# Two node stages of a graph network rebuilt as pipelines over tiles of 128 nodes

### What does this kernel compute?

```python
h = jnp.maximum(_layernorm(x, axis=-1), 0.0)           # node stage before layer 0
#   in _L0_gnn_ref(h, ...):
xs = s @ W1_s / np.sqrt(MUL0)                          # table that the edges gather
xv = jnp.einsum('nmc,mk->nkc', v, W1_v) / np.sqrt(MUL1)
...                                                    # edges; agg = segment_sum(msg, dst)
out_s = agg_s @ W2_s / np.sqrt(96.0) + s @ Wsc_s / np.sqrt(MUL0)
out_v = (agg_v and v through W2_v, Wsc_v, likewise)
scalars, gates = silu(out_s[:, :64]), silu(out_s[:, 64:96])
feats = [scalars, out_v * gates]
x = x + h + feats
h = jnp.maximum(_layernorm(x, axis=-1), 0.0)           # node stage before layer 1
#   in _L1_gnn_ref(h, ...):
s_n, v_n = _equiv_layernorm(s, v, gamma_s, beta_s, gamma_v)
msg_s = (s_n @ Ws_src)[src] + (s_n @ Ws_dst)[dst]      # two tables, src and dst; vectors likewise
...                                                    # edges, softmax by destination, sums
x = x + (h + ...)
```

### Which lines change?

`setup_steps` and `node_phase(0)` become one block, `node0`; `layer0_update` and `node_phase(1)` become another, `between`. The input is read in seven chunks of seven tiles. Mean and variance come from `bn_stats` and `bn_aggr` tile by tile; the layer norm with its ReLU is one ScalarE instruction a tile, with a bias and a scale for each partition. In `node0` the statistics run two chunks ahead of the matmuls; the sums' tile `agg0` is zeroed by GpSimd, no longer by VectorE. In `between` the gate and the first statistics follow the update's matmuls by chunks; one square root over all 49 variances joins the first pipeline to the second, which takes ReLU, second norm, turning, product and output. The residual's addition there goes to GpSimd. The weights of both later products are loaded and scaled in `node0`; gamma is folded into the weights, and beta becomes a row added to the product (one more matmul in `node0`). Tables are stored by chunks of seven tiles. The host hands x over with its vector part ordered by component. Steering tables that nothing read are gone. The core of the diff:

```diff
-def setup_steps(k):
...
-def node_phase(k, layer):
...
-def layer0_update(k):
...
+def node0(k):
+
+    nc, a, W = k.nc, k.a, WINDOWS
+    C = 7
+    NCH = W // C
+    assert NCH * C == W
+    cols, T = 352, 3
+    run = lambda c: slice(c * C, (c + 1) * C)
...
+                for c in range(NCH):
+                    sp.dma_start(k.resid[:, run(c), :], rows(a["x"], c)).then_inc(s_load[c], 16)
...
+                pool.memset(k.agg0[:, :, :], 0.0).then_inc(s_zero, 1)
...
+                for w in range(W + 1):
+                    if w < W:
+                        turn(w)
+                    if w == 1:
+                        pe.wait_ge(s_ready, 1)
+                    if w > 0:
+                        product(w - 1)
...
+                def root(c):
+                    act.wait_ge(s_std_in, c + 1)
+                    act.activation(std[:, run(c)], var[:, run(c)], ACT.Sqrt).then_inc(s_std_out, 1)
+
+                def relu(w):
+                    act.wait_ge(s_scale, w // C + 1)
+                    act.activation(feat[:, w, :], k.resid[:, w, :], ACT.Relu, bias=nmr[:, w:w + 1],
+                                   scale=rstd[:, w:w + 1]).then_inc(s_feat, 1)
+
+                def evacuate(w):
+                    t = w % T
+                    act.wait_ge(s_turn, w + 1)
+                    wait(act, s_prod, w - T + 1)
+                    act.copy(turned[:, t, 0:P], turn_ps[t][:, 0:P]).then_inc(s_turned, 1)
+                    act.copy(turned[0:D - P, t, P:2 * P], turn_ps[t][0:D - P, P:2 * P]).then_inc(s_turned, 1)
+
+                root(0)
+                for w in range(C):
+                    relu(w)
+                root(1)
+                for w in range(W):
+                    evacuate(w)
+                    if w + C < W:
+                        relu(w + C)
+                    if w % C == 5 and w // C + 2 < NCH:
+                        root(w // C + 2)
+
+            @block.vector
+            def _(dve):
+                link = Chain(dve, s_chain)
+
+                def stats(c, ws):
+                    dve.wait_ge(s_load[c], 16)
+                    for w in ws:
+                        link.note(dve.bn_stats(st[:, w, :], k.resid[:, w, :]))
+                    link.settle()
+                    for w in ws:
+                        link.note(dve.bn_aggr(mv[:, w, :], st[:, w, :]))
+
+                def variance(c):
+                    link.settle()
+                    dve.tensor_scalar(var[:, run(c)], mv[:, run(c), 1:2].rearrange("p j a -> p (j a)"), EPS, None,
+                                      ALU.add).then_inc(s_std_in, 1)
+
+                def scale(c):
+                    dve.wait_ge(s_std_out, c + 1)
+                    link(dve.reciprocal(rstd[:, run(c)], std[:, run(c)]))
+                    dve.scalar_tensor_tensor(nmr[:, run(c)], mv[:, run(c), 0:1].rearrange("p j a -> p (j a)"), -1.0,
+                                             rstd[:, run(c)], ALU.mult, ALU.mult).then_inc(s_scale, 1)
+
+                def residual(c):
+                    dve.wait_ge(s_feat, (c + 1) * C)
+                    link(dve.tensor_tensor(k.resid[:, run(c), :], k.resid[:, run(c), :], feat[:, run(c), :], ALU.add))
+
+                def emit(w):
+                    c = w // C
+                    dve.wait_ge(s_prod, w + 1)
+                    wait(dve, s_store[c % 2], 32 * (c // 2))
+                    dve.tensor_copy(outb[:, w % (2 * C), :], prod_ps[w % T][:, 0:cols]).then_inc(s_out, 1)
+
...
+                def fold_scales():
+
+                    dve.wait_ge(s_shift, 1)
+                    link.note(dve.tensor_copy(k.shift[:, :], shift_ps[:, 0:2 * D]))
+                    link.note(dve.tensor_scalar(k.wt_e[:, 0, :], k.wt_e[:, 0, :], k.gam[:, 0:1], None, ALU.mult))
+                    link(dve.tensor_scalar(k.wt_e[0:V0, 1, :], k.wt_e[0:V0, 1, :], k.gam[0:V0, 1:2], None, ALU.mult))
+
+                dve.wait_ge(s_iota, 5)
+                link(dve.tensor_scalar(k.ident[:, :], k.iota[:, :], pid[:, 0:1], None, ALU.is_equal))
+                groups_of_steps()
+                stats(0, range(C))
+                variance(0)
+                stats(1, range(C, 2 * C))
+                scale(0)
+                variance(1)
+                scale_weights()
+                scale(1)
+                rows_of_steps()
+                for w in range(W):
+                    c, q = w // C, w % C
+                    if c + 2 < NCH and q < 4:
+                        lo = (c + 2) * C + 2 * q
+                        stats(c + 2, range(lo, min(lo + 2, (c + 3) * C)))
+                        if q == 3:
+                            variance(c + 2)
+                    emit(w)
+                    if q == C - 1:
+                        if c + 2 < NCH:
+                            scale(c + 2)
+                        residual(c)
+                        if c == 2:
+                            scale_later()
+                fold_scales()
...
+def between(k):
+
+
+
+    nc, a, W = k.nc, k.a, WINDOWS
+    C = 7
+    NCH = W // C
+    cols, T, LEAD = 2 * D, 2, 3
+    run = lambda c: slice(c * C, (c + 1) * C)
+    with ExitStack() as ctx:
...
+                for c in range(NCH):
+                    pool.wait_ge(s_feat, (c + 1) * C)
+                    pool.tensor_tensor(k.resid[:, run(c), :], k.resid[:, run(c), :], agg[:, run(c), 0:D], ALU.add).then_inc(s_add, 1)
...
+            @block.sync
+            def _(sp):
+                for c in range(NCH):
+                    sp.dma_start(own[:, run(c), :], rows(k.selfc, c)).then_inc(s_own[c], 16)
+                for c in range(NCH):
+                    sp.wait_ge(s_out_e, (c + 1) * C)
+                    sp.dma_start(rows(k.table_src, c), agg[:, run(c), 0:D]).then_inc(s_store, 16)
+                    sp.dma_start(rows(k.table_dst, c), agg[:, run(c), D:2 * D]).then_inc(s_store, 16)
+                sp.wait_ge(s_store, 32 * NCH)
+
...
+                for w in range(W + 1):
+                    if w < W:
+                        turn(w)
+                    if w > 0:
+                        product(w - 1)
+                for w in range(W + 1):
+                    if w < W:
+                        turn_e(w)
+                    if w > 0:
+                        product_e(w - 1)
+
+            @block.scalar
+            def _(act):
+                def evacuate(w):
+                    act.wait_ge(s_turn, w + 1)
+                    wait(act, s_prod, w - T + 1)
+                    act.copy(turned[:, w % T, :], turn_ps[w % T][:, 0:AGG0]).then_inc(s_turned, 1)
+
+                def silu(c):
+                    act.wait_ge(s_out, (c + 1) * C)
+                    wait(act, s_gated, c - 1)
+                    act.activation(sil[:, c % 2, :, :], own[:, run(c), 0:96], ACT.Silu).then_inc(s_sil, 1)
+
+                def relu(w):
+                    act.activation(agg[:, w, 0:D], k.resid[:, w, :], ACT.Relu, bias=nmr[:, w:w + 1],
+                                   scale=rstd[:, w:w + 1]).then_inc(s_feat, 1)
+
+                def root(c):
+                    act.wait_ge(s_std_e_in, c + 1)
+                    act.activation(std_e[:, :, run(c)], var_e[:, :, run(c)], ACT.Sqrt).then_inc(s_std_e_out, 1)
+
+                def evacuate_e(w):
+                    t = w % T
+                    act.wait_ge(s_turn_e, w + 1)
+                    wait(act, s_prod_e, w - T + 1)
+                    act.copy(turned_e[:, t, 0:P], turn_e_ps[t][:, 0:P]).then_inc(s_turned_e, 1)
+                    act.copy(turned_e[0:D - P, t, P:2 * P], turn_e_ps[t][0:D - P, P:2 * P]).then_inc(s_turned_e, 1)
+
+                for w in range(W):
+                    evacuate(w)
+                    if w % C == 1 and w > C:
+                        silu(w // C - 1)
+                silu(NCH - 1)
+                act.wait_ge(s_std_in, 1)
+                act.activation(std[:, :], var[:, :], ACT.Sqrt).then_inc(s_std_out, 1)
+                act.wait_ge(s_scale, 1)
+                for w in range(2 * C):
+                    relu(w)
+                root(0)
+                for w in range(2 * C, 2 * C + LEAD):
+                    relu(w)
+                for w in range(W):
+                    evacuate_e(w)
+                    if w + 2 * C + LEAD < W:
+                        relu(w + 2 * C + LEAD)
+                    if w % C == 1 and w // C + 1 < NCH:
+                        root(w // C + 1)
+
+            @block.vector
+            def _(dve):
+                link = Chain(dve, s_chain)
+                flat = lambda ap: ap.rearrange("p j a -> p (j a)")
+
+                def add(w):
+                    dve.wait_ge(s_prod, w + 1)
+                    dve.wait_ge(s_own[w // C], 16)
+                    dve.tensor_tensor(own[:, w, :], own[:, w, :], prod_ps[w % T][:, 0:192], ALU.add).then_inc(s_out, 1)
+
+                def gate(c):
+                    dve.wait_ge(s_sil, c + 1)
+                    s, v = k.resid[:, run(c), 0:S0], k.resid[:, run(c), S0:D]
```

(190 more changed lines are left out.)

391 lines of the change are left out of this document (135 added, 256 removed).

### What did one profiled run look like?

One profiled execution on the slowest core, in us unless ns is written; L12 is line 12 of the kernel. 1 busy time (PEld: TensorE's weight loads), 2 busy tenths in 40 slices (PEclk: granted clock), 3 DMA queues, 4 the chain that ended last, 5 costly groups with the idle time before them and its releaser, 6 DMA issues. The chain is left out here.

```text
span 4436.1 us, 116920 instructions
## 1 busy us (share of the span) xinstructions
PE 3920.2 (88%) x25972; PEld 3165.2 (71%) x25973; DVE 3685.0 (83%) x8916; ACT 3028.6 (68%) x10041; POOL 2800.8 (63%) x2878
## 2 busy tenths in 40 slices
PE   0899999999998265999999999999999999948999
PEld 0466666666666234888888888888888888837886
DVE  7388888888885755999999999999999999977773
ACT  0377777777774113888888888888888888836661
POOL 0477777777771016777777777777777777705660
PEclk9899999999999677999999999999999999979995
DMA  1333333222331023343334333333333333327761
GB/s 42 108 72 71 72 71 71 69 69 68 70 70 40 21 72 76 107 110 105 109 106 109 106 110 106 109 107 108 106 109 106 108 107 108 104 76 212 216 194 36
DMA packets 492591, 425.43 MB, mean 96 GB/s; under 512 B 263635, under 2 KB 397950, under 8 KB 492286
## 3 DMA queue, kind: packets, MB, share of 16 engines
q0 software_dynamic: 119808, 204.63, 18.3%
q1 hardware_dynamic: 371774, 219.04, 17.4%
q10 hardware_dynamic: 832, 0.09, 0.0%
HBM read 330.98 MB, written 92.43 MB: 95 GB/s over the span
## 5 line engine op out<-in xcount | busy, mean ns | idle before, releaser
L664 POOL DMA_INDIRECT e_rows<-table,e_src x832 | 855.1, 1028 | 299.4 <-issue 204.6
L1025 POOL DMA_INDIRECT e_msg<-table_src,e_ends x832 | 853.6, 1026 | 284.8 <-issue 264.7
L1035 POOL DMA_INDIRECT e_far<-table_dst,e_ends x832 | 827.9, 995 | 253.5 <-issue 252.0
L1068 PE MATMUL psum<-ident,e_q 128*128 128x128 f32 (+1 forms) x4992 | 707.0, 278 | 118.0 <-ACT e_t L1185 89.3
L1185 ACT COPY e_t<-psum 128x512 f32<-128x512 f32 (+1 forms) x1248 | 688.9, 588 | 152.7 <-PE psum L1068 151.1
L1068 PEld LDWEIGHTS psum<-ident,e_q 128*128 128x128 f32 (+1 forms) x4992 | 554.6, 140 | 284.5 <-ACT e_t L1185 239.2
L711 PE MATMUL psum<-e_msg,e_sel 128*128 128x384 f32 x2048 | 704.0, 486 | 1.5 <-DVE agg L817 1.5
L711 PEld LDWEIGHTS psum<-e_msg,e_sel 128*128 128x128 f32 x2048 | 381.9, 190 | 208.0 <-DVE e_msg L809 2.7
L701 PE MATMUL psum<-e_fc,e_hid 65*128 65x192 f32 x2048 | 405.3, 341 | 0.0
L701 PEld LDWEIGHTS psum<-e_fc,e_hid 65*128 65x128 f32 x2048 | 329.3, 191 | 99.5 <-issue 99.3
L754 ACT ACTIVATE e_msg<-e_wsv,e_sh 128x64 f32<-128x64 f32 x1536 | 391.5, 336 | 3.3 <-DVE e_wsv L795 3.3
(11 more groups left out here) (232 smaller groups left out, 9337.3 us busy)
## 6 DMA issues: line engine op xcount, KB each, us to landing
values<-e_outv SPq DMA_DIRECT2D x208, 320.0 KB
s_value<-values SPq DMA_DIRECT2D x208, 320.0 KB, 3.4
e_rows<-table,e_src POOLq DMA_INDIRECT x832
e_rbf<-in_ea_q SPq DMA_DIRECT2D x208, 64.0 KB
e_msg<-table_src,e_ends POOLq DMA_INDIRECT x832
e_far<-table_dst,e_ends POOLq DMA_INDIRECT x832
e_embed<-in_ea_h SPq DMA_DIRECT2D x256, 40.0 KB
e_y<-in_ea_g SPq DMA_DIRECT2D x208, 36.0 KB
```

What stands on the lines that cost most here:

```text
L664: pool.indirect_dma_start(out=rows[:, par, lane, :], out_offset=None, in_=k.table0[:, :], in_offset=bass.IndirectOffsetOnAxis(ap=src[:, pa ...
L1025: pool.indirect_dma_start(out=msg[:, par, lane, :], out_offset=None, in_=k.table_src[:, :], in_offset=bass.IndirectOffsetOnAxis(ap=ends[:, ...
L1035: pool.indirect_dma_start(out=far[:, slot, lane, :], out_offset=None, in_=k.table_dst[:, :], in_offset=bass.IndirectOffsetOnAxis(ap=ends[: ...
L1068: ins = pe.transpose(turn_ps[bank][0:m, lane * P:(lane + 1) * P], src[:, lane, lo:lo + m], k.ident[:, :])
```

### How long did it take before?

| what | value |
|---|---|
| time, median of 3 executions | 4430.32 us (4428.71 to 4434.79) |
| the profiled execution: time / span | 4437.91 us / 4436.1 us |
| mean granted TensorE clock | 0.952 of full speed |
| busy over the span: PE, PEld, DVE, ACT, POOL | 3920.2, 3165.2, 3685.0, 3028.6, 2800.8 us |

### What was predicted before the run?

The prediction took both node stages to be bound by VectorE first and TensorE after, one behind the other. Its terms, 62 + 11 - 12 + 100 - 20 = 141 us of gain, led to 4288 us, between 4254 and 4320.

### Faster or slower?

Faster: a run takes 2.7% less time than it did.

| | before | after |
|---|---|---|
| time, median of 4 | 4432.56 us (4428.71 to 4438.39) | 4311.69 us (4304.46 to 4319.85) |
| ratio, 95% interval | | 0.9727 [0.9701, 0.9753] |
| span of the profiled execution | 4436.1 us | 4303.2 us |
| mean granted clock | 0.952 | 0.959 |

The kernel became faster by 120.9 us by the medians, 132.9 us by the two profiled spans. Columns: stretch, its length, busy us (instructions) of PE, PEld, DVE, ACT, POOL, then PEclk, DMA share, GB/s.

The account below looks back on a forecast made before the run.

Parts of the forecast that it names:

- the change overlaps the norms with them: Both node stages: VectorE's norms run beside TensorE's matmuls instead of ahead of them; with the weights term, 141 us in sum.
- First stage: Before layer 0: matmul loop starts at 30 us, takes 76, last store 6; 112 us against 174, a gain of 62.
- Update loop: Update matmuls: VectorE's gate, in lumps of 5.6 us against two PSUM buffers, stalls TensorE; 72 us against 60, loss 12.
- Between the loops: Between update and second loop: last gate, root, ReLUs and first norms remain, 25 us of 125.5; a gain of 100.
- Second loop with its store: Second node stage: VectorE takes 1.8 us a tile for 35 tiles, then TensorE 1.42; 89 us against 69.5, loss 20.
- Weights: Ahead of the update: the 12.6 us wait for weights goes, a gain of 11 us.
- The edge stages: The edge stages, outside the two node stages: no change.

### Why was the prediction right in size, and wrong in its reason?

The prediction said: faster, 4288 us, within 4254 to 4320. Measured: 4311.69 us, 120.9 us below the kernel before, where 141 had been summed (which gives 4289, not 4288). The first stage below is the set-up and the norm with its matmul loop before layer 0; the second is the update's matmul loop, the gates and norms between the loops, and the second matmul loop.

**Main cause.** Before, TensorE idled until 102.5 us at the start, while VectorE made six passes over all 49 tiles, and for 118.2 us between the two loops of the second stage, of which VectorE was busy for 111. After, it starts at 28.8 us, and the gap is 18.6 us. The prediction put this down to overlap ("the change overlaps the norms with them", the matmuls). That step credits overlap with too much: with the new instructions in full, but all norms and gates outside the matmul loops, the kernel took 4354.7 us against 4434.9 before, so 80.2 of the 120.9 us come without overlap. They come from preparation that is shorter or earlier. TensorE's first loop starts at 52.8 us instead of 102.5; 22.7 us of this are VectorE's earlier start on the statistics, at 23.2 us instead of 45.9 (x is loaded from 1.3 us on, not from 25.7), and 27.0 us the shorter way from there to the first turn (statistics in one pass, ReLU and scaling on ScalarE). The gap between the loops is 95.9 us instead of 118.2, and weights loaded ahead take away 14 us before the update. Overlap adds about 41 us (120.9 - 80.2), because part of what it hides it gives back in the loops: by the two traces it hides 24.0 us ahead of the first loop and 77.3 between the loops, and makes the update loop 25.2 and the second loop 19.6 us longer (36.4 in a second trace of the changed kernel). What overlap would have been worth with the old, longer passes was not run.

**First stage, forecast 112 us, measured 113.2 and, in a second trace of the same kernel, 108.1.** The forecast let TensorE start once the first chunk's norm and the steering tables were there, at an estimated 30 us. It started at 28.8, but that they agree is luck: the tables came at 35.5 us and did not hold the first turn. What held it was VectorE's first instruction there on loaded data, a shift over 208 columns, which took 15.90 us beside GpSimd's 16.10 us zeroing of the sums' tile. So the zeroing, moved off VectorE, where it had taken 16.06 us, cost VectorE nearly as much as before. With the zeroing cut into later pieces the shift took 0.27 us, the first turn came at 13.2 us and the stage ended at 102.0. The Trainium skill, page "SBUF — State Buffer", section "Who interferes with whom", says that VectorE in a two-port mode and GpSimd take turns on one port pair, whoever comes second waiting for the whole instruction; the 15.90 us of the shift, which started 0.3 us behind the zeroing, and the 0.27 us without it agree. The two traces of the changed kernel differ in how long the first loop's matmuls ran at half rate, with 1.38 us for a pair of 352 columns instead of 0.76: until about 50 us in the one and 36 in the other.

**Update loop, forecast 72 us, measured 91.4.** This is the term that was mis-sized. Its base was misread, too: the loop before took 67.7 us, not 60, since the stretch was cut before its end; so the loss is 24 us, not 12. The mechanism was named: VectorE's gate comes in lumps, against two PSUM banks for TensorE's products. The lumps were shorter than forecast, 4.6 us against 5.6; the price was not only the stop, 16.4 us in all, but also what followed: after a stop of 2.48 us six matmuls took 2.07 us instead of 1.14. With four banks and the same work on VectorE the loop took 66.9 us at a granted clock of 1.00 (0.90 with two), and the kernel 4284.7 us. The Trainium skill, page "TensorE: Matmul & The Clock Gate", section "A second HAM failure mode: psum-queue depth-cycling", tells of a bf16 kernel in which short idles between groups of matmuls make the engine alternate between its two rates; these rows, of fp32 matmuls, agree.

**Between the loops, forecast 25 us, measured 18.6.** The forecast counted the time to the first output, the measurement ends at the first turn; and the stretch before was 118.2 us, not the 125.5 of the forecast, for the same cut. In the sum the cut cancels: update loop and gap, 185.9 us together before, were to become 97 and became 110.0. The last gate, the one root, fourteen ReLUs and the first scalings fill the gap as forecast.

**Second loop with its store, forecast 89 us, measured 91.4 and, in a second trace of the same kernel, 108.** The forecast made this loop VectorE's, at 1.8 us a tile of small instructions. Their sizes were right, 216 and 241 ns for the two statistics against 208 and 243, but they are not what lengthens the loop, so the close number is luck. What does is TensorE's rate. In the second trace the clock was at 0.50 at the start and, after GpSimd's additions to the residual, again for the last 30 us of the loop. Without these seven additions the clock, once up, stayed up, TensorE no longer waited for VectorE's output, and the scaling beside them fell from 478 to 306 ns. The loop still took 84 us, as the clock rose late; so the additions explain the falls, as far as one trace without them shows, and the late rise is not explained. Without overlap the loop takes 66.2 us.

**Weights, forecast 11 us, measured 14.** TensorE's first turn of the update followed the last sum of the edges after 14.7 us before and 0.3 after.

**The edge stages**, said not to change, moved by +3.5 and -3.2 us: nothing in sum.

In the second stage the terms add up as -14 (weights) + 24 (update loop) - 100 (gap) + 20 (second loop with store) = -70 us, where -79 had been forecast; in the first, -63 for -62. The medians show 12 us less gain than the two traced spans, since the traced execution was 6.7 us below its median after the change and 5.3 above it before. In the second trace of the changed kernel the second loop was 16.8 us longer, the first stage 5.1 and the update loop 2.6 shorter, and the span 4314.3 us instead of 4303.2.

### What carries over to other kernels?

Before crediting a pipeline with a gain, run its new instructions without the overlap: here two thirds of the gain stayed. When a slow engine's work comes in lumps inside a matmul loop, count buffers against the lump, not against the mean: by 4.6 us of lump against 1.3 us a tile four banks are wanted, and the two more were worth 27 us (4311.7 - 4284.7); three were not run. Work moved to GpSimd isn't free where VectorE shifts, scales or multiplies from SBUF to SBUF beside it: here such instructions took up to as long as GpSimd's. And where a loop's length changes from one execution to the next, one trace that meets a forecast doesn't confirm it.

### What did the runs show of the hardware?

- While GpSimd ran its 2.54 us addition, a 64-column scaling of VectorE took 2.62 us instead of 0.3; TensorE then waited 1.86 us for a bank, and its next matmuls ran at half rate. In the run with four banks (timeline, columns as before):

```profile
1476.46 2.62 DVE L1846 TENSOR_SCALAR agg<-agg,u_rs_e,u_nms 128x64 f32<-128x64 f32 x1
1476.49 2.54 POOL L1691 TENSOR_TENSOR resid<-resid,agg 128x1120 f32<-128x1120 f32 x1 [9.72 <-ACT agg L1760]
...
1479.94 1.03 PE L1732 MATMUL psum<-wt_e,u_turned_e 128*128 128x320 f32 x2 [1.86 <-DVE agg L1855]
...
1480.90 0.69 PE L1733 MATMUL psum<-wt_e,u_turned_e 32*128 32x64 f32 x2
```

- Statistics beside GpSimd did not suffer, while a multiplication with both inputs in SBUF and an addition of a constant did. In the changed kernel, over 7 columns each, these two took 1.27 and 2.42 us, against 0.17 without the additions; `bn_stats` of 96 columns took 0.24 us during such an addition as without one:

```profile
1432.97 2.54 POOL L1691 TENSOR_TENSOR resid<-resid,agg 128x1120 f32<-128x1120 f32 x1 [141.47 <-ACT agg L1760]
1433.07 0.24 DVE L1824 BATCH_NORM_STATS2 u_st_e<-agg 128x6 f32<-128x96 f32 x1
...
1434.28 1.27 DVE L1834 TENSOR_TENSOR u_tmp<-u_mv_e 128x7 f32<-128x7 f32 x1
...
1435.85 2.54 POOL L1691 TENSOR_TENSOR resid<-resid,agg 128x1120 f32<-128x1120 f32 x1 [0.33 <-ACT agg L1760]
1435.99 2.42 DVE L1837 TENSOR_SCALAR u_var_e<-u_mv_e 128x7 f32<-128x7 f32 x1
```

- TensorE stayed at a granted clock of 0.50, that is 1.2 GHz, for long while it was fully busy: 30 us at the end of one loop, some 38 us at the start of another. The same loop of the same kernel took 85.8 us in one execution and 102.6 in another.
- In the first 20 us of the first loop PEclk reads 1.00, but a pair of 352-column matmuls took 1.38 us, and 0.76 from 50 us on; the starts of the pairs lie 2.41 and 1.32 us apart. So the row does not show the slow stretch, and the durations do:

```profile
36.71 1.38 PE L1493 MATMUL psum<-n_wt,n_turned 128*128 128x352 f32 x2
...
51.95 0.76 PE L1493 MATMUL psum<-n_wt,n_turned 128*128 128x352 f32 x2
```
